# The W_out product in plain fp32, without splits, in a fused graph attention and self-attention kernel

## The edit

The three fp32r products of a W_out tile become one plain fp32 product, which reads em and wout as they are. The steps em_hi, em_lo, wo_hi and wo_lo are gone with their buffers. The heads' features get four buffers for three and em three for two, and wout, x1, the transposed x1, q and k get tensors of their own instead of sharing. There are 22 dummy products for 16. The constants (128 x 136) and the adjacency matrix are loaded on the queue of SyncE, behind the weights of the heads, and no more on ScalarE's. All places in the lists and all banks are new.

```diff
     "tensor": [
-        ("features0", (1, 3, 14, 20, 28, 31, 55, 74)),
-        ("spread_a", (2, 4, 5, 7)),
-        ("features1", (6, 8, 9, 10, 19, 26, 35, 75)),
-        ("scores1", (13, 16, 21, 32, 36, 41, 50, 65)),
-        ("project_bv", (18,)),
-        ("features_out_a", (43, 47, 57, 61, 77, 84, 101, 105)),
-        ("features_out_b", (46, 52, 60, 69, 82, 93, 103, 112)),
-        ("scores2", (49, 59, 66, 76, 88, 98, 106, 118)),
+        ("features0", (1, 2, 10, 12, 19, 21, 22, 97)),
+        ("spread_a", (3, 4, 7, 9)),
+        ("features1", (5, 6, 8, 11, 25, 31, 48, 61)),
+        ("scores1", (15, 18, 20, 23, 33, 40, 42, 62)),
+        ("features_out_a", (39, 41, 47, 60, 71, 87, 95, 113)),
+        ("features_out_b", (43, 45, 50, 64, 76, 89, 98, 115)),
+        ("scores2", (49, 51, 54, 68, 79, 92, 101, 118)),
+        ("project_bv", (135,)),
...
     "vector": [
-        ("a_split", (-1,)),
-        ("w_lo0", (0,)),
-        ("x_lo", (1, 3)),
-        ("masks", (2,)),
-        ("fold_out", (11, 21, 24, 27)),
-        ("lin1", (12, 15, 20, 30, 35, 38, 52, 68)),
-        ("bias_bo", (16,)),
-        ("elu1a", (28, 34, 42, 50, 64, 78, 87, 96)),
-        ("wo_out", (46, 57, 62, 74, 85, 99, 122, 142)),
-        ("mask3b", (164, 173, 188, 199, 221, 231, 242, 250)),
-        ("mask3a", (167, 175, 186, 204, 225, 230, 244, 251)),
+        ("x_lo", (0, 2)),
+        ("a_split", (1,)),
+        ("w_lo0", (3,)),
+        ("masks", (10,)),
+        ("fold_out", (12, 28, 30, 31)),
+        ("lin1", (13, 16, 19, 23, 35, 37, 42, 67)),
+        ("elu1a", (27, 32, 40, 61, 63, 90, 92, 132)),
+        ("wo_out", (43, 48, 50, 70, 82, 100, 121, 153)),
+        ("mask3a", (170, 176, 190, 206, 224, 237, 243, 253)),
+        ("mask3b", (173, 179, 193, 208, 222, 235, 244, 261)),
+        ("bias_bo", (183,)),
...
     "scalar": [
-        ("wh_out0", (5, 9, 14, 24, 34, 44, 72, 82)),
-        ("wh_out1", (8, 10, 19, 29, 32, 46, 68, 85)),
-        ("wo_hi", (15, 23, 30, 36)),
-        ("exp_ha", (27, 38, 45, 56, 62, 84, 94, 98)),
-        ("em_hib", (35, 50, 55, 69, 74, 81, 97, 112)),
-        ("em_hia", (40, 47, 54, 63, 73, 87, 99, 105)),
+        ("wh_out1", (7, 9, 12, 18, 27, 35, 64, 79)),
+        ("wh_out0", (8, 11, 13, 16, 29, 36, 46, 87)),
+        ("exp_ha", (28, 37, 40, 50, 55, 73, 74, 92)),
...
     "gpsimd": [
-        ("wo_lo", (6, 8, 9, 12)),
-        ("em_loa", (11, 14, 20, 21, 26, 28, 36, 42)),
-        ("em_lob", (13, 17, 18, 22, 25, 27, 38, 44)),
-        ("attn_lo", (19, 23, 34)),
+        ("attn_lo", (13, 16, 19)),
...
 BANKS = {
-    "as": (1, 0, 3, 4),
-    "wh0": (0, 2, 4, 5, 2, 0, 7, 3),
-    "h0": (7, 1, 2, 0, 2, 5, 4, 4),
-    "wo": (3, 1, 5, 1, 1, 6, 0, 2),
+    "as": (2, 3, 2, 0),
+    "wh0": (0, 1, 3, 5, 1, 4, 0, 2),
+    "h0": (5, 1, 4, 1, 2, 2, 7, 5),
+    "wo": (6, 2, 3, 1, 5, 5, 0, 6),
...
-WARM = 16
+WARM = 22
...
 
-        R_XT, R_WH, R_E1, R_P1T, R_EM, R_E2, R_P2T, R_GAT = 4, 3, 3, 2, 2, 3, 2, 4
-        R_EL = 2
...
         w_hi, w_lo = sb("w_hi", [128, KT, WC], fp32r), sb("w_lo", [128, KT, WC], fp32r)
+        wout = sb("wout", [128, HT, F2])
...
         em_all = sb("em_all", [128, R_EM, HT * N])
-        em_hi, em_lo = ring("em_hi", R_EL, [128, HT, N], fp32r), ring("em_lo", R_EL, [128, HT, N], fp32r)
-        wout_hi, wout_lo = sb("wout_hi", [128, HT, F2], fp32r), sb("wout_lo", [128, HT, F2], fp32r)
...
-        x1_all = sb("x1_all", [128, HT * F2])
-        x1 = [x1_all[:, i * F:(i + 1) * F] for i in range(GRAPHS)]
-        wout = x1_all[:, :].rearrange("p (t o) -> p t o", o=F2)
-
-        def quads(flat):
-            return [flat[:, i * 2 * F:(i + 1) * 2 * F].rearrange("p (k g n) -> p k g n", g=2, n=N) for i in range(4)]
-
-        x1t_parts = quads(w_hi[:, :, :].rearrange("p k c -> p (k c)"))
-        x1t_hi, x1t_lo = x1t_parts[0:R_X1T], x1t_parts[R_X1T:]
-        qk_parts = quads(xt[:, :, :, :].rearrange("p g k n -> p (g k n)"))
-        qt, kt = qk_parts[0:R_QK], qk_parts[R_QK:]
+        x1 = ring("x1_", GRAPHS, [128, F])
+        x1t_hi, x1t_lo = ring("x1t_hi", R_X1T, [128, KT, 2, N], fp32r), ring("x1t_lo", R_X1T, [128, KT, 2, N], fp32r)
+        qt, kt = ring("qt", R_QK, [128, KT, 2, N]), ring("kt", R_QK, [128, KT, 2, N])
...
+            sp.dma_start(const[:, :], consts).then_inc(s_const_in, 16)
+            sp.dma_start(adj_i[:, :], adj).then_inc(s_adj, 16)
...
             def features_out(g, half):
 
-                wait_once(pe, s_wolo, 4)
-                pe.wait_ge(s_emlo[half], g + 1)
+                wait_once(pe, s_foldout, 4)
+                pe.wait_ge(*read_out(f"h{half}", g))
                 dst = (tile("wo", g) if half else take("wo", g))[:, 0:F2]
                 for t in range(half * HALF, half * HALF + HALF):
-                    hi, lo = em_hi[g % R_EL][:, t, :], em_lo[g % R_EL][:, t, :]
-                    mm(dst, lo, wout_hi[:, t, :], start=(t == 0), stop=False)
-                    mm(dst, hi, wout_lo[:, t, :], start=False, stop=False)
-                    last = mm(dst, hi, wout_hi[:, t, :], start=False, stop=(t == HT - 1))
+                    last = mm(dst, em[g % R_EM][:, t, :], wout[:, t, :], start=(t == 0), stop=(t == HT - 1))
                 if half:
                     last.then_inc(s_womm, 1)
...
             def exp_h(g, b):
 
                 act.wait_ge(s_htmm[b], g + 1)
-                wait(act, s_emlo[b], g - R_EM + 1)
+                wait(act, s_womm, g - R_EM + 1)
                 activation(em[g % R_EM][:, HALF * b:HALF * (b + 1), :], split_tile(f"h{b}", g, HALF), ACT.Exp,
                            bias=minus_one[:, :]).then_inc(s_eh[b], 1)
-
-            def em_high(g, b):
-
-                act.wait_ge(*read_out(f"h{b}", g))
-                wait(act, s_womm, g - R_EL + 1)
-                activation(em_hi[g % R_EL][:, HALF * b:HALF * (b + 1), :], em[g % R_EM][:, HALF * b:HALF * (b + 1), :],
-                           ACT.Copy).then_inc(s_emhi[b], 1)
-
-            def w_out_high(i):
-                act.wait_ge(s_foldout, i + 1)
-                activation(wout_hi[:, 2 * i:2 * i + 2, :], wout[:, 2 * i:2 * i + 2, :], ACT.Copy).then_inc(s_wohi, 1)
...
             def x1t_hi_out(g):
-
-                for c in range(CH):
-                    wait_once(act, s_whmm[c], GRAPHS)
                 act.wait_ge(s_x1tmm, g + 1)
...
 
             act.dma_start(a_in[:, :], a_heads).then_inc(s_asel, 16)
             act.dma_start(sel_in[:, :], a_select).then_inc(s_asel, 16)
-            act.dma_start(const[:, :], consts).then_inc(s_const_in, 16)
-            act.dma_start(adj_i[:, :], adj).then_inc(s_adj, 16)
             act.wait_ge(s_ones, 4)
             activation(warm[:, :], neg_half[:, :], ACT.Exp)
             run("scalar", {
...
                                        op0=ALU.mult, op1=ALU.add).then_inc(s_z1, 1)
 
             def x1_norm(g):
-
-                wait_once(dve, s_wolo, 4)
-                wait_once(dve, s_wsum, 3)
                 dve.wait_ge(s_rstd[1], g + 1)
                 V.tensor_scalar(x1[g][:, :], y1[g % R_Y1][:, :], mv[1][g][:, 0:1], rstd[1][g][:, :], ALU.subtract,
                                 ALU.mult).then_inc(s_x1, 1)
...
                 P.tensor_tensor(lo[:, :, :], attn_in[attn_names[i]], hi[:, :, :].bitcast(fp32),
                                 ALU.subtract).then_inc(s_attnlo, 1)
 
-            def em_low(g, b):
-
-                part = slice(HALF * b, HALF * (b + 1))
-                pool.wait_ge(s_emhi[b], g + 1)
-                P.tensor_tensor(em_lo[g % R_EL][:, part, :], em[g % R_EM][:, part, :],
-                                em_hi[g % R_EL][:, part, :].bitcast(fp32), ALU.subtract).then_inc(s_emlo[b], 1)
-
-            def w_out_low(i):
-                part = slice(2 * i, 2 * i + 2)
-                pool.wait_ge(s_wohi, i + 1)
-                P.tensor_tensor(wout_lo[:, part, :], wout[:, part, :], wout_hi[:, part, :].bitcast(fp32),
-                                ALU.subtract).then_inc(s_wolo, 1)
-
             def sum_w_out(_):
 
                 pool.wait_ge(s_foldout, 4)
...
```

More of the change, by code:

```diff
@@ L12 @@
         ("warm", (0,)),
-        ("features0", (1, 3, 14, 20, 28, 31, 55, 74)),
-        ("spread_a", (2, 4, 5, 7)),
[3 rows of a table removed]
-        ("project_bv", (18,)),
[3 rows of a table removed]
-        ("colsum", (40,)),
-        ("features_out_a", (43, 47, 57, 61, 77, 84, 101, 105)),
-        ("features_out_b", (46, 52, 60, 69, 82, 93, 103, 112)),
[3 rows of a table removed]
[L28 to L33, removed]
[6 rows of a table removed]
-        ("out_projection", (150, 166, 173, 183, 187, 190, 197, 198)),
+        ("features0", (1, 2, 10, 12, 19, 21, 22, 97)),
+        ("spread_a", (3, 4, 7, 9)),
[6 rows of a table added]
+        ("features_out_a", (39, 41, 47, 60, 71, 87, 95, 113)),
+        ("features_out_b", (43, 45, 50, 64, 76, 89, 98, 115)),
+        ("colsum", (44,)),
[3 rows of a table added]
+        ("transpose_gat", (69, 75, 83, 94, 102, 111, 127, 134)),
```

(92 more changed lines are left out.)

## The computation

```python
Wh = jnp.einsum('bnf,hfo->bhno', x, W)             # 4 heads, 256 -> 256
e = f1[:, :, :, None] + f2[:, :, None, :]          # f1, f2: Wh times the halves of a
e = leaky_relu(e, 0.01), masked by adj
heads = jnp.einsum('bhnm,bhmo->bhno', softmax(e), Wh)
h = elu(heads), heads side by side                 # 128 x 1024 per graph
out = elu(gat_heads(h, adj, W_out, a_out))         # h @ W_out: 1024 -> 256
y = layernorm(relu(out @ w1 + b1) @ w2 + b2 + out) * gamma + beta
x = layernorm(x + y)
q, k, v = x @ Wq.T + bq, x @ Wk.T + bk, x @ Wv.T + bv
attn = softmax(where(adj == 0, -inf, q k.T / sqrt(32)))
x = layernorm(x + (attn @ v) @ Wo.T + bo)
```

## The kernel as it stood

| | us |
|---|---|
| time, median of 3 runs | 174.86 (173.91 to 175.11) |
| the profiled execution's own time | 174.74 |
| its span on the slowest core | 173.2 (cores: 167.7 to 173.2) |
| PE busy, of the span | 154.5 (89%) |
| VectorE busy | 139.4 (81%) |
| ScalarE busy | 116.0 (67%) |
| GpSimd busy | 78.1 (45%) |
| chain that ended last: PE, DVE, issue, ACT | 55%, 14%, 10%, 9% |
| 16 dummy products (L473) | start 1.87, end 7.33 |
| first features (L488) | start 7.72 |
| PE's longest wait, ahead of spread_a (L478) | 3.17, until 14.06 |
| wout_hi (L750, ACT) and wout_lo (L1199, POOL) | 2.5 and 5.7 in 4 pieces each |

### Its profile

How to read it: one execution, slowest core, us unless ns; L and a number is a source line. 1 busy time by engine, 2 the same in 40 slices (tenths; PEclk the granted TensorE clock), 3 DMA queues, 4 the chain that set the end, 5 groups by cost and what they waited for, 6 DMA issues and landing times.

```text
span 173.2 us, 4857 instructions; the slowest of 8 cores (167.7 to 173.2 us)
## 1 busy us (share of the span) xinstructions
PE 154.5 (89%) x1222; PEld 134.6 (78%) x1222; DVE 139.4 (81%) x419; ACT 116.0 (67%) x386; POOL 78.1 (45%) x93
## 2 busy tenths in 40 slices
PE   5956999988599999998989989999999999999760
PEld 2314899977499999988979979798997988897540
DVE  1349848999989985796766899999988999789873
ACT  3224328689569879757757452557999999999900
POOL 0007003743995782672556785842122560044612
PEclk9995589999879999999999999999999999999995
DMA  3899998100000000000000000000000000001112
GB/s 48 220 292 236 269 182 262 47 0 0 6 0 0 2 4 0 2 4 0 4 4 0 0 0 6 0 0 6 2 0 4 2 6 0 4 0 37 61 61 93
DMA packets 5106, 8.05 MB, mean 46 GB/s; under 512 B 468, under 2 KB 3796, under 8 KB 4952
## 3 DMA queue, kind: packets, MB, share of 16 engines
q1 hardware_dynamic: 4736, 7.60, 16.6%
q10 hardware_dynamic: 344, 0.14, 0.4%
HBM read 6.70 MB, written 1.05 MB: 45 GB/s over the span
## 4 chain that ended last, share of the span: by engine, by line
PE 55%; DVE 14%; issue 10%; ACT 9%; DMA 5%; POOL 2%; SPq 1%; DVEq 1%; POOLq 0%; ACTq 0%
DMA e_all<-w_heads 5%; ACT e_all L830 5%; PE psum L529 4%; PE psum L582 4%; PE psum L499 3%; DVE p3t_all L957 3%; PE psum L574 3%; PE psum L500 3%; PE psum L540 3%; PE psum L501 3%; PE psum L541 3%; PE psum L542 3%; PE psum L644 2%; PE psum L561 2%; PE psum L617 2%
## 5 line engine op out<-in xcount | busy, mean ns | idle before, releaser
L1193 POOL TENSOR_TENSOR em_lo<-em_all,em_hi 128x512 fp32r<-128x512 f32 x16 | 21.6, 1353 | 14.7 <-ACT em_hi L745 14.7
L1238 POOL TENSOR_TENSOR rstd<-ve,neg_half 128x1 f32<-128x1 f32 x24 | 14.1, 588 | 28.5 <-DVE ve L1055 28.2
L830 ACT ACTIVATE e_all<-e_all,nb 128x128 f32<-128x128 f32 x64 | 24.9, 405 | 0.0
L540 PE MATMUL psum<-wout_hi,em_lo 128*128 128x258 f32 x64 | 19.2, 300 | 0.9 <-POOL em_lo L1193 0.9
L717 ACT ACTIVATE wh<-psum,one 128x344 f32<-128x344 f32 x24 | 12.7, 543 | 10.5 <-PE psum L501 9.3
L499 PE MATMUL psum<-w_hi,xt_lo 128*128 128x344 f32 x44 | 17.1, 389 | 1.1 <-DVE em_all L1012 0.7
L542 PE MATMUL psum<-wout_hi,em_hi 128*128 128x258 f32 x64 | 18.1, 283 | 0.0
L541 PE MATMUL psum<-wout_lo,em_hi 128*128 128x258 f32 x64 | 18.1, 282 | 0.0
L1175 POOL TENSOR_TENSOR xt_lo<-xt,xt_hi 128x256 fp32r<-128x256 f32 x6 | 5.4, 902 | 25.8 <-ACT xt_hi L710 25.8
L529 PE MATMUL psum<-p1t,wh 128*128 128x128 f32 x128 | 16.4, 277 | 0.4 <-ACT p1t L732 0.2
L529 PEld LDWEIGHTS psum<-p1t,wh 128*128 128x128 f32 x128 | 15.5, 193 | 1.3 <-issue 1.0
(11 more groups left out here) (149 smaller groups left out, 482.4 us busy)
## 6 DMA issues: line engine op xcount, KB each, us to landing
x_all<-w_out SPq DMA_DIRECT2D x1, 1024.0 KB, 13.0
xn<-x SPq DMA_DIRECT2D x1, 1024.0 KB, 18.2
out<-fin SPq DMA_DIRECT2D x8, 128.0 KB, 1.8
ffn_w<-w_ffn SPq DMA_DIRECT2D x1, 768.0 KB, 16.1
tail<-w_attn SPq DMA_DIRECT2D x3, 256.0 KB, 14.8
e_all<-w_heads SPq DMA_DIRECT2D x2, 344.0 KB, 7.6
xt<-x_t SPq DMA_DIRECT2D x1, 512.0 KB, 10.3
e_all<-w_heads SPq DMA_DIRECT2D x1, 336.0 KB, 9.4
```

Of the source, the lines that this page charges most:

```text
L540: mm(dst, lo, wout_hi[:, t, :], start=(t == 0), stop=False)
L830: last = activation(e3[g % R_E3][:, i, :], e3[g % R_E3][:, i, :], ACT.Exp, bias=nb3[g][:, i:i + 1], accum_out=sum3[g][:, head:head + 1])
L1193: P.tensor_tensor(em_lo[g % R_EL][:, part, :], em[g % R_EM][:, part, :], em_hi[g % R_EL][:, part, :].bitcast(fp32), ALU.subtract).then_inc ...
L1238: P.tensor_tensor(rstd[i][g][:, :], ve[i][g][:, :], neg_half[:, :], ALU.pow).then_inc(s_rstd[i], 1)
```

## On the chip

The edit saved 4.9% of the run time.

| | before | after |
|---|---|---|
| time, median of 4 runs, us | 174.54 (173.91 to 175.11) | 166.04 (165.59 to 166.29) |
| span of the profiled execution, slowest core, us | 173.2 | 164.3 |
| spans of the cores, us | 167.7 to 173.2 | 162.8 to 164.3 |
| granted clock of the cores | 0.950 to 0.996 | 0.989 to 0.999 |

The ratio is 0.9511, with a 95% interval of 0.9468 to 0.9554: 4.9% faster, where 171.5 us was forecast.

What follows compares the result with a forecast made beforehand. It held that latency counts, the elu splits delaying TensorE's products, and that ScalarE and GpSimd don't bound. Terms +5 -6 -1 +1 -2 = -3 gave 171.5 us, range 167 to 177.

Steps and rivals of the forecast that it cites:

- a longer W_out product: Over 64 tiles TensorE issues plain fp32 products at 0.44 us a tile instead of 0.36 for three split ones: about +5 us.
- closed holes: TensorE's waits at 73.8 to 88.6 and 96.6 to 103.9 us, laid to split latency, partly close: about -6 us.
- W_out's own split: From 40 to 52 us, VectorE keeps its work but loses the split of W_out behind it: about -1 us.
- six more dummy products: At the start, 22 dummies instead of 16 push TensorE's first product back: about +1 us.
- an earlier second part of the features: At the start, spread_a's new bank and the later constants shorten TensorE's 3.17 us wait ahead of spread_a: -2 us.
- the start: Opening stretch: +1 us for more dummies, -2 us for spread_a's new bank and later constants, no gain from the clock.
- no higher clock: From 14 to 22.5 us TensorE's clock was 0.50, the lower level; no rise was counted on, so no us given.
- The two terms of the start without the clock: First product about 1 us later through more dummies; 2 us given back by spread_a's new bank and later constants.
- The plain product: W_out product without splits: +5 us longer issue, -6 us of TensorE's waits, -1 us for splitting W_out on VectorE.
- The rival: Middle waits are VectorE's own order, so 5 us of longer products stay: about 178 us; slower by over 1%, chance 0.26.

## Afterwards

### Why the prediction was wrong

The time was 166.04 us, 5.5 us under the forecast of 171.5 and just under its range of 167 to 177; the direction was right. The forecast was the sum of a longer W_out product (+5), closed holes (-6), W_out's own split (-1), six more dummy products (+1) and an earlier second part of the features (-2).

**The main cause, the start, was mis-sized: -1 us forecast, -3.1 to -5.3 measured.** (Sizes are differences of medians, or, where called so, differences of the ratios to runs of the kernel before on the same chip.) The step that failed was the sentence that no higher clock was to be counted on in the features' stretch. Before the change, TensorE waited up to 3.2 us between its first features and the next ones, for the second part of the heads' weights. From 14 to 22.5 us the granted clock then was 0.50 to 0.60 of full speed on seven of eight cores, so at the lower level of 1.2 GHz for most of the stretch; there a product of 344 columns in fp32r starts 0.29 us after the one before instead of 0.16. After the change every core has 1.00 there. With the old start put back into the changed kernel (16 dummy products, constants loaded ahead of the weights) it took 171.29 us instead of 166.04: 5.25 us of the 8.5 gained. The new start put alone into the kernel before brought 174.34 to 170.89.

The two terms of the start without the clock came out near their sizes or better. The first features start at 8.0 to 9.6 us instead of 6.8 to 8.6, about the 1 us that was forecast; the first fp32r products of the features start at 11.5 to 12.6 us instead of 13.1 to 15.7, and already with the new start in the old orders at 12.7 to 13.5.

The price of the clock alone was to be had from one profile: in the kernel with the old start, two cores that waited 1.89 and 1.71 us and resumed at 12.95 and 12.83 us went on at 1.00 and at 0.51, and ended at 164.3 and 168.7 us. It was even there before the change: core 4 of the kernel before had a mean clock of 0.996 and a span of 167.7 us, the others 0.950 to 0.978 and 170.8 to 173.2. The spread of the cores is read from the page's first line, and the prediction did not ask what it was. The Trainium skill says in "TensorE: Matmul & The Clock Gate", Part 1, that the throttled state is the default and activity releases it, and that where a kernel meets the gate varies from run to run. These traces agree: idleness came ahead of every fall at the start, the clock came back in unbroken work (0.73 from 22.5 to 26 us on the core that fell, 1.00 later), and of two cores with like waits one fell (0.51) and one did not (1.00).

**Why the start was better.** The time is that of the slowest of eight cores. With 16 dummies alone put back the kernel took 167.03 us, with the early constants alone 167.89, with both 171.29: 1.0, 1.9 and 5.25 us (2.2, 2.3 and 5.2 by the ratios), so by the medians the two together cost 2.4 us more than their sum, by the ratios 0.7. The clocks show why the sum is passed: a core with a mean clock of 0.965 to 0.968 stands in one of four runs with 16 dummies alone, in one of four with the early constants alone, in all four with both, and in none of the changed kernel. Without that one run each, the medians of the halves are 166.73 and 167.54. The prediction had priced the later constants and spread_a's new bank at 2 us together. The constants and the adjacency matrix are only 132 KB, but with them in front of the weights ScalarE's second weight copy starts between 10.1 and 12.1 us on the eight cores, and with them behind between 9.4 and 10.2; TensorE's longest wait for the split weights is 1.98 us in the one case and 0.33 in the other. The bank was in no run by itself.

**The plain product came out near its sum by luck: -2 us forecast, -1.8 to -2.8 measured, but both large steps were too large.** The 5 us of longer issue came from 0.08 us a tile, and the 0.12 us of a split product hold only inside a run of them: the first of each run took 0.20. By the starts W_out grew by 3.2 us (24.5 to 27.7), and by 3.4 us with all orders kept. The 6 us of holes were read from stretches in which the chain of waits ran through other engines, 7 and 13 us long; TensorE meanwhile worked on other graphs and was busy 49.99 of the 52 us from 52 to 104. Its waits behind 22.5 us were 6.9 us on the slowest core; the plain product took about 4 us off them (7.7 to 4.1 with the new start and all orders kept), and from 52 to 104 us TensorE was then busy 52.00 of 52 us. That kernel took 168.7 us against 170.89 without the plain product, and the plain product alone brought the kernel before from 174.34 to 172.2. W_out's own split, -1 us, was not measured by itself.

**The new orders, banks, the fourth feature buffer and the tensors of their own had no term, and are worth 2.7 us** (168.7 to 166.04). The start and these together account for the miss. TensorE idles 0.6 us from 22.5 to 52 us, where the old orders, with the same start and product, leave 2.8. The first W_out product starts at 41.4 us, with the old orders and the same start and product at 47.3, in the kernel before at 54.2. With the old start and the plain product in both, the new orders brought only 172.2 to 171.29 us, 0.9 (1.5 by the ratios): a good part of their worth hangs on the new start. Orders, banks and buffers were not told apart, and which of the new places does it stays open.

**The rival was wrong.** It held that the middle's holes were VectorE's order and would stay, with 5 us added, 178 us. The plain product alone, with every old order kept, was 1% faster. It was right in part: in the old orders with the new start and the plain product, TensorE still waits 1.6 us for VectorE's e.

In all, one after the other: -3.5 for the start, -2.2 for the plain product and -2.7 for the orders, -8.4 of the 8.5 us measured. By the ratios the three are 3.1, 2.8 and 2.7 us, so that in this sequence the start leads by little. Taken off last, in the new orders, it is worth 5.25; that TensorE has hardly another gap left there fits this, but was not tested by itself.

### What to carry to other kernels

When eight cores run one program, look at their clocks and spans first: a core that kept the clock through the start is a ready measurement of what the others lose there. Two small cures for the same gap, more filler and an earlier input, are to be tried together, since the slowest core decides and either alone may leave one core behind. Cost products by the distance of their starts, the first of each run too, and never by summed busy time. A stretch in which the chain runs through other engines is not idle time of TensorE: a hole that can close is one that its own waits show. A split that saves 3.3 us of issue is still a loss where dropping it takes 4 us of waits off TensorE.

### What the runs showed of the hardware that was not expected

- The clock's fall differs by core for like waits, and outlasts them by far. In the changed kernel with the old start, after a wait of 1.7 us it stood at 0.50 to 0.51 from 14 to 22.5 us with TensorE busy throughout, and the core ended 4.4 us later than one that waited 1.9 us and kept it; another waited 1.5 us twice and kept it too. Spans go with the mean clock: in that execution 163.5 to 164.3 us at 0.992 to 0.999, 165.1 at 0.980, and 168.7 to 169.7 at 0.965 to 0.967.
- Busy time misled by far: W_out's groups fell from 55.4 to 30.6 us while TensorE issued 3.2 us longer. Each product is shown with its tail (282 to 300 ns for starts mostly 120 ns apart, and 381 ns for starts 218 ns apart), so that more and shorter products count their tails more often.
- Two small loads of 68 and 64 KB on another queue, issued ahead of the weights, held back the copy of the weights' second block by 1.9 us on the latest core, and spread it over 2.0 us on the eight cores instead of 0.8 (one profiled execution each).
